# The product with the values in two halves in the last twelve attention steps

## The diff under test

In steps 244 to 255 the product with the values of two steps before is issued in two parts: the columns of the first 256 queries behind the first block of scores, the other 256 behind the third. Each part goes over all four heads. The waits of the product stand before the first part, and the signal that it is done is given by the second. The products of the last two steps, behind the loop, stay whole, as do those of all earlier steps.

```diff
--- before.py
+++ after.py
@@ -756,19 +756,29 @@
                                             start=True, stop=True)
                 last.then_inc(st_full[kh], 1)
 
-            def p_t_v(s):
+            def p_t_v(s, half=None):
 
                 n, qh, t = step_of(s)
+                if half == 1:
+                    for h in range(HG):
+                        last = nc.tensor.matmul(bank_u[32 * h:32 * h + 32, 256:512],
+                                                v_stage[:, n % 2, key_tile(s, h), h, :],
+                                                probs[:, s % NP_SLOTS, h, 256:512], start=False, stop=t == 7)
+                    last.then_inc(pv_done, 1)
+                    return
                 if t == 0 and s:
                     pe.wait_ge(u_taken, s // 8)
                 if s % 16 == 0:
                     pe.wait_ge(v_staged, n + 1)
                 pe.wait_ge(diag_done, s + 1)
                 pe.wait_ge(st_free, st_done(s, HG - 1))
+                at = slice(0, 512) if half is None else slice(0, 256)
                 for h in range(HG):
-                    last = nc.tensor.matmul(bank_u[32 * h:32 * h + 32, :], v_stage[:, n % 2, key_tile(s, h), h, :],
-                                            probs[:, s % NP_SLOTS, h, :], start=t == 0, stop=t == 7)
-                last.then_inc(pv_done, 1)
+                    last = nc.tensor.matmul(bank_u[32 * h:32 * h + 32, at], v_stage[:, n % 2, key_tile(s, h), h, :],
+                                            probs[:, s % NP_SLOTS, h, at], start=t == 0,
+                                            stop=t == 7 and half is None)
+                if half is None:
+                    last.then_inc(pv_done, 1)
 
             def project_out(c, psum, done):
 
@@ -837,12 +847,17 @@
             for s in range(NSTEP):
                 tiles = tiles_of_step(s)
                 scores(s, 0)
+
+                if s >= LAST:
+                    p_t_v(s - LAG, 0)
                 scores(s, 1)
                 if tiles:
                     tile_far(tiles[0])
                     tile_near(tiles[0])
                 scores(s, 2)
-                if s >= LAG:
+                if s >= LAST:
+                    p_t_v(s - LAG, 1)
+                elif s >= LAG:
                     p_t_v(s - LAG)
                 scores(s, 3)
                 j = max_of_step(s)
```

## The computation

```python
def attn(x, W_qkv, b_qkv, W_out, b_out):          # x 4 x 1024 x 128, 16 heads of 8
    q, k, v = split(x @ W_qkv.T + b_qkv)
    scores = einsum('bhqd,bhkd->bhqk', q, k) / sqrt(8)
    bias = -slopes[:, None, None] * abs(pos[None, :] - pos[:, None])
    probs = softmax(scores + bias[None])
    return einsum('bhqk,bhkd->bhqd', probs, v) @ W_out.T + b_out

def ffn(x, centroids, expert_biases, Ws_up, Ws_down, W_up, W_down):
    shared = silu(x @ Ws_up) @ Ws_down
    aff = x @ centroids.T
    idx = top_k(aff + expert_biases, 8)           # 8 of 64 experts for each token
    w = sigmoid(aff[idx]); w = w / (w.sum() + 1e-8)
    return shared + sum(w[e] * (silu(x @ W_up[e]) @ W_down[e]) for e in range(64))

x = layernorm(x + attn(x))
x = layernorm(x + ffn(x))
```

## The kernel as it stood

| what | value |
|---|---|
| time, median of 3 runs | 1161.62 us (1159.55 to 1161.69) |
| the profiled execution | 1159.66 us, span 1157.8 us |
| TensorE matmuls, busy | 1073.0 us (93%) |
| VectorE, busy | 1037.4 us (90%) |
| ScalarE, busy | 932.7 us (81%) |
| product with the values, L769 | 2048 matmuls, 606 ns each, 273.6 us busy |
| exponentials, L1053 | 1024, 604 ns each, 537.3 us busy |

### Profiler output for the unedited kernel

How to read it: one execution, slowest core, us unless ns; L and a number is a source line. 1 busy time by engine, 2 the same in 40 slices (tenths; PEclk the granted TensorE clock), 3 DMA queues, 4 the chain that set the end, 5 groups by cost and what they waited for, 6 DMA issues and landing times. The chain is left out here.

```text
span 1157.8 us, 22928 instructions
## 1 busy us (share of the span) xinstructions
PE 1073.0 (93%) x7560; PEld 570.5 (49%) x7560; DVE 1037.4 (90%) x2015; ACT 932.7 (81%) x1780; POOL 307.4 (27%) x453
## 2 busy tenths in 40 slices
PE   6669999999999999999999997699999998999993
PEld 3223333333333333333333333478888875788882
DVE  3679999999999999999999995889999988999996
ACT  6448888888888888888888886488888877888883
POOL 3513444644344444434433342200000001000001
PEclk9769999999999999999999999699999999999997
DMA  5762445343444334343432101356666644666661
GB/s 173 226 163 75 132 133 147 111 120 102 118 110 115 110 103 109 106 120 112 117 103 78 35 19 45 116 206 230 237 243 240 232 146 181 228 232 238 243 215 37
DMA packets 89123, 167.99 MB, mean 145 GB/s; under 512 B 21029, under 2 KB 52773, under 8 KB 80293
## 3 DMA queue, kind: packets, MB, share of 16 engines
q1 hardware_dynamic: 88072, 165.72, 45.2%
q10 hardware_dynamic: 932, 0.80, 0.2%
HBM read 138.95 MB, written 26.74 MB: 143 GB/s over the span
## 5 line engine op out<-in xcount | busy, mean ns | idle before, releaser
L1185 DVE CUSTOM_DVE_ANT_0 junk<-ring_a,corr_add_sb 128x1024 bf16<-128x1024 f32 x512 | 601.8, 1218 | 40.3 <-PE ring_a L723 29.4
L1053 ACT ACTIVATE probs<-banks 128x512 f32<-128x512 f32 x1024 | 537.3, 604 | 95.7 <-PE banks L753 84.9
L753 PE MATMUL banks<-stack 60*128 60x128 bf16 (+3 forms) x1792 | 315.8, 290 | 9.0 <-DMA stack<-max_rows 6.3
L1494 POOL TENSOR_TENSOR probs<-probs,corr_mul_sb 128x256 f32<-128x256 f32 x256 | 186.8, 730 | 390.9 <-ACT probs L1053 390.4
L769 PE MATMUL banks<-probs,v_stage 128*32 128x512 f32 x2048 | 273.6, 606 | 2.5
L753 PEld LDWEIGHTS banks<-stack 60*128 60x128 bf16 x1792 | 128.7, 94 | 286.7 <-ACT probs L1053 253.8
L710 PE MATMUL ring_a<-stack 58*128 58x512 bf16 x512 | 200.6, 393 | 13.7 <-DVE row_max L1185 12.2
L913 PE MATMUL banks<-x_hi,w_two 128*128 128x512 f32 x528 | 210.2, 399 | 0.0
L723 PE MATMUL ring_a<-stack 58*128 58x128 bf16 (+2 forms) x1280 | 202.4, 256 | 0.0
L1365 DVE TENSOR_TENSOR hid_w<-cb,hid 128x512 f32<-128x512 f32 x256 | 177.3, 693 | 26.5 <-ACT hid L1108 1.2
L1108 ACT ACTIVATE hid<-banks 128x512 f32<-128x512 f32 x264 | 158.3, 600 | 50.0 <-PE banks L913 49.9
(11 more groups left out here) (100 smaller groups left out, 635.9 us busy)
## 6 DMA issues: line engine op xcount, KB each, us to landing
cb<-cw_dram SPq DMA_DIRECT2D x64, 1024.0 KB, 5.0
part_raw<-w_dram SPq DMA_DIRECT2D x66, 256.0 KB, 5.0
stack<-k_dram SPq DMA_DIRECT2D x94, 96.0 KB
stack<-k_dram SPq DMA_DIRECT2D x31, 288.0 KB
w_dram<-part_raw SPq DMA_DIRECT2D x33, 256.0 KB, 3.6
u_dram<-part_raw SPq DMA_DIRECT2D x32, 256.0 KB, 3.0
stack<-q_dram SPq DMA_DIRECT2D x30, 192.0 KB
stack<-q_dram SPq DMA_DIRECT2D x90, 64.0 KB
```

The lines of the kernel that those rows point to most:

```text
L753: last = nc.tensor.matmul(banks[:, entry % 3, 128 * lo:128 * lo + width], stack[64 * kh:64 * kh + ROWS_B, n % 3, kc:kc + 128], stack[64 * ...
L1053: nc.scalar.activation(probs[:, s % NP_SLOTS, i, :], banks[:, b_entry["st", s, i] % 3, :], ACT.Exp).then_inc(st_free, 1)
L1185: nc.vector.tensor_tensor_reduce(out=junk[:, entry % 2, :], in0=ring_a[:, entry % 2, :], in1=corr_add[:, h, 896 - 128 * qt:896 - 128 * qt ...
L1494: nc.gpsimd.tensor_tensor(blk, blk, mul, ALU.mult).then_inc(diag_done, 1)
```

## Timing with the edit

Change in run time: +0.34%.

The changed kernel took 1165.06 us in the median of 6 runs (1162.74 to 1166.85), the kernel before 1160.59 us in 6 (1159.13 to 1163.32): ratio 1.0034, interval 1.0019 to 1.005. That is slower by 0.34%, outside the range forecast. The profiled execution took 1162.74 us.

What follows compares the result with a forecast made beforehand. ScalarE and TensorE were to share the pace in the last twelve steps, with VectorE's chain and TensorE limiting from step 252. 0.4 us earlier against 0.6 to 1.0 us later gave about no change: 1161.8 us, range 1159.2 to 1163.8.

Steps and rivals of the forecast that it cites:

- the sum: Last twelve steps: 0.4 us earlier, 0.6 to 1.0 us later, about no change, 1161.8 us.
- the shorter steps 244 to 249: Steps of 2.39 us were to fall to some 2.15 to 2.3 us, about 1 us over six, little reaching the end.
- the halved matmuls: Product on TensorE: a half estimated at about 0.63 us, not 0.53, so some 0.2 us more TensorE per step.
- the extra turn between scores and product: TensorE, each changed step: one more turn between the two kinds of matmul, named with no size of its own.
- TensorE becomes the bound from step 252 on: From step 252 TensorE has little slack, so 0.2 us per step is added rather than hidden, perhaps 0.6 us over four.
- ScalarE's gaps in the first six steps do not count: Steps 244 to 249: filling ScalarE's 0.34 us waits mostly lengthens its 1.60 us wait behind the remainder of x.
- an earlier inverse root of the variance: VectorE's normalisation waits 1.07 us for the inverse root; two shorter steps were to advance it some 0.4 us.
- The copy of the accumulator in step 250: Step 250: the first half waits for this copy with one block of scores ahead instead of three, up to 0.4 us.
- The range: Forecast time of the whole kernel: 1159.2 to 1163.8 us around 1161.8 us.

## Review

### Why the prediction was wrong

**The step that failed** is the sum, in two of its terms. It let the shorter steps 244 to 249 bring the later ones 0.4 us forward; they came 0.06 us forward. It charged the four steps from 252 on with perhaps 0.6 us, out of 0.2 us a step for the halved matmuls, and named the extra turn between scores and product without giving it a price; these steps cost 0.95 us. So a loss of 0.2 to 0.6 us was forecast, and the last twelve steps lost 1.05, 1.04 and 2.51 us in three traces. With 1.05 us in their place the forecast would still have lain below its upper bound of 1163.8 us. The first measurement was 4.5 us above the kernel before, and in its pair of traces 2.09 of 3.1 us stood before any changed instruction.

**The main cause.** The change costs TensorE 0.20 to 0.26 us in each step in which TensorE sets the pace. A half of the product with the values, alone between blocks of scores, takes 0.57 or 0.58 us until the next scores start; the undivided product took 1.00 us. The three blocks of scores that stood together took 0.53 us; now one takes 0.31 us and the other two together 0.32. So step 252 went from 3.14 to 3.40 us, and the last four steps lost 0.26, 0.25, 0.20 and 0.24 us. With both halves in a row at the old place step 252 took 3.15 us and the twelve steps cost 0.07 us, so halving and the added instructions cost next to nothing: the turns from scores to product and back do. Behind the loop the products of the last two steps took another 0.15 us more, 2.16 for 2.01 us to the next matmul. The 0.34% of the first measurement are not the size of this cost.

**TensorE becomes the bound from step 252 on: right in kind, too small.** The prediction took 0.2 us more per step there, "perhaps 0.6 us over four steps" as the part that would show. All of it shows: 0.95 us over the four, and with the halves apart in steps 250 to 255 alone the twelve steps cost 1.09 us. The half itself was forecast at 0.63 us and measured 0.64. What was sized wrongly is the price of a turn: a run of three blocks of scores broken into one and two costs 0.10 us per step, for which the prediction set nothing, and the product broken in two 0.15 us, for which it set 0.2. The Trainium skill, TensorEngine Tiling (Array Packing), Key Properties, says that changing the tiling mode drains TensorE. The trace agrees as far as it goes, since the scores use 60 x 128 weights and the product 128 x 32, and only the order with more changes between them costs; no run here changed the mode alone.

**ScalarE's gaps in the first six steps do not count: right.** The 0.34 us wait of each step largely went; with the halves apart in steps 244 to 249 alone ScalarE's work was 1.23 us ahead at step 250. None of it arrived: TensorE stands before VectorE's remainder of x (`x_lo`, x less its rounded value), and its wait there grew from 0.65 to 2.11 us, after which step 252 was 0.25 us behind. By the traces it was behind because the lead moved a second correction of GpSimd in among the twelve normalisations ahead of the remainder, which took 4.04 us for 3.68. With the whole change the wait is 1.42 us. The prediction let 0.4 us through by way of an earlier inverse root of the variance. That failed: counted from step 243, the root's result came 0.10 us earlier, and the transposition behind the remainder of x started at 701.57 for 699.54 us, which is 0.06 us earlier once the 2.09 us ahead of step 243 are taken off.

**The copy of the accumulator in step 250: right in kind, too small.** The first half of that step has to wait for the accumulator's copy, which was forecast to cost up to 0.4 us; with the halves apart in steps 250 to 255 alone, that step's correction came 0.65 us later. In the whole change the slack ahead of step 252 absorbed it.

**The clock: not foreseen.** In one of three traces of the changed kernel the granted clock was 0.51 for about 3 us behind TensorE's longer wait, at the level of 1.2 GHz, and the twelve steps cost 2.51 instead of 1.05 us. In both traces of the kernel before, with a wait of 0.65 us, the clock stayed at 1.00. The Trainium skill, TensorE: Matmul & The Clock Gate, part 1, says that the clock has these two states and that the same kernel meets the gate in a different phase at its start from run to run. Three traces with the same wait, one of them at the lower clock behind it, agree with that. That the wait brings the fall about is not shown: with the halves apart in steps 244 to 249 alone it was 2.11 us, and the clock stayed at 1.00. How often it falls over many executions is open.

**The range: too narrow.** It was built on 3 runs of the kernel before, 1159.55 to 1161.69 us. The same kernel later ran from 1156.51 to 1167.42 us, on two chips. A part of this spread is shown: transfers of the first 48 steps land at different times in each execution, and one and the same changed program was 2.09 us behind, 0.85 us behind and 1.06 us ahead of the first trace of the kernel before at step 243. The stretch behind step 255 differed by some 0.7 us between these traces; what makes the rest is not shown. The measured mean over all runs is 1.5 us above the kernel before, give or take at least 0.9, as three sets of runs gave 4.1, 0.2 and 1.6 us; that is near the 1.05 to 2.51 us of the traces. Why the first six runs all fell so high can't be read from one trace and stays open. The program itself is not the reason, as its ratio was 0.9999 in the next 11 runs and 1.0015 in 12 more. That the time fell outside the range was in good part bad luck.

### What to carry to other kernels

Filling a gap of one engine pays only as far as the next thing that all engines wait for; look for that wait first, and ask what the gained time will do there. A faster engine also moves other engines' work, here a second correction of GpSimd in beside VectorE's normalisations, and behind a wait that has grown the granted clock is worth a look. On TensorE count the turns between matmuls of different shape and not only the matmuls: the same two halves cost next to nothing in a row and 0.25 us per step apart. When the change is smaller than the spread of runs, line up two traces at a work item that occurs in each step; the part before the first changed instruction tells how much of the difference is not yours.

### What was not expected of the hardware

TensorE fell to its lower clock in the middle of dense work, behind a single wait of 1.42 us, in one trace of three; over the 24 us ahead of the fall, the wait among them, it had been busy for 21.80 us at a granted clock of 1.00. In another trace of the same program it was busy for the same 21.80 us of such a stretch, with the same wait, and the clock did not fall. Two halves of a product overlap so well that the second starts 0.46 us after the first and the pair takes 1.00 us, as the whole does. VectorE's twelve normalisations ahead of the remainder of x took 3.68 us in the kernel before and 4.04 with the halves apart in the first six steps, the same instructions on the same data; that is how a faster ScalarE ended 0.25 us later at step 252. The traces show where the time went. In all eight, a normalisation held up beside a correction of GpSimd ends 0.08 or 0.09 us after that correction and lasts 0.40 to 0.92 us, against 0.33 to 0.35 us for one with no GpSimd work beside it. Not all work is held up: beside GpSimd's inverse root a normalisation lasted 0.34 us, and VectorE's remainder of x lasted 0.68 us with a correction beside it and without. That the correction holds the normalisation is read from these coincidences; no run moved the correction alone.
